# Four new order lists for the interleaved programs of a twelve-stage decoder kernel

### Which function is being tuned?

```python
for attn, xattn, ffn in LAYERS:          # 4 layers, 12 stages
    x = layernorm(x + attn(x))           # l0a: fp16-rounded, l1a: windowed, l2a: kernelized, l3a: linear
    x = layernorm(x + xattn(x, ctx))     # l0x: masked, l1x: gated, l2x: with a bias per head, l3x: two factors
    x = layernorm(x + ffn(x))            # l0f, l2f: routed experts; l1f, l3f: quantized MLPs
```

### What was edited?

Only the four strings in `ORDER` differ. Every program, step, tile, wait and load stays as it is; what changes is the sequence in which each engine takes the steps of the programs in flight. `l2x0*8` means eight steps of l2x0 in a row. All four lists are rewritten nearly throughout. The diff is cut here to the GpSimd list, and to the ends of layer 1 and the beginning of layer 2 on TensorE and VectorE:

```diff
 ORDER = {
     "tensor": """
...
-        l1x0*3 l1x1 l1x0*3 l1x1*3 l1x0 l1x1 l1x0 l1x1*2 l1x0 l1x1*4 l1f0 l1x1 l1f0 l1x1 l1x0*7 l1f1*2 l1x1*4
-        l1f0 l1x1*3 l1f1 l1f0 l1x0 l1f1 l1f2 l1x1 l1f2 l2a0 l1f3*2 l2a0 l1f2 l2a0 l1f2 l1f3 l2a0 l1f3 l2a0
-        l1f0 l2a0 l2a1 l2x0 l2a1 l1f1 l2x0 l2a1 l2x0 l2a1 l2x0 l2x1 l2a1 l2x0 l2a1 l2x1 l1f2 l2x0 l2x1 l2x0*2
+        l1f0 l1x1 l1f0 l1x1 l1x0*8 l1f1*2 l1x1*8 l1f0 l1f1 l1f0 l1f1 l1f2*2 l1f3*2 l1f0 l2a0*2 l1f2 l2a0
+        l1f2 l1f3 l2a0 l1f3 l2a0*2 l2x0 l1f1 l2x1 l2a1*2 l1f2 l1f3 l2a1 l2a0 l2x0*2 l2a1 l2x0 l2a1 l2x0 l2a1
...
     "gpsimd": """
-        l0x0*5 l0a0 l0x0 l0x1 l0a0 l0a1 l0x0 l0x1 l0x0 l0x1 l0a1 l0x0 l0x1 l0x0*2 l0x1*3 l0x0*2 l0x1*2
-        ternary*2 l0f0 l1a1 l0f0 l1a0*2 l0f1*2 l1a1 ternary l1x0 ternary l1a0 ternary*3 l1a1 l1a0 l1x0
-        ternary*2 l1a1 ternary l1x1 l1a0*2 l1x1 ternary*2 l1a1 ternary*3 l1x0 l1x1 l1a1 l1x0 l1f0*2 l1x1 l1f0
-        l1f1 l1f0 l1f1*2 l1x0 l1f1 l1f2 l1f0 l1x1 l1f2 l1f1 l1x0 l1x1 l1f0 l1f1 l1f3*2 l1f2 l1f3 l1f2*2 l1f3
-        l1f0 l2x0*2 l1f3 l2x0 l1f1 l1f2 l2x0 l1f3 l2x0 l2a0 l1f2 l1f3 l2x1 l2x0 l2a1 l2a0 l2x0 l2x1 l2x0 l2a1
-        l2x1 l2x0 l2x1*2 l2x0 l2x1 l2x0 l2x1 l2x0 l2x1 l2x0 l2x1 l3a0 l3a1 l2f0*2 l2f1 l3a0 l2f1 l3x0 l3a1
...
+        l0x0*5 l0a0*2 l0x0 l0x1*2 l0a1 l0x0 l0x1 l0a1 l0x0*3 l0x1 l0x0 l0x1*2 l0x0 l0x1*2 l0x0 l0x1 ternary
+        l0f0 l1a0 ternary*2 l1a0 l0f1 l0f0 l1a1 l0f1 l1a1 l1a0 l1a1 l1x0 l1a0 l1a1 ternary*8 l1x1 l1x0
+        ternary l1x1 l1a0 l1a1 ternary*2 l1a0 l1x0 l1x1 l1a1 l1x0 l1f0 ternary l1f0 l1x1 l1f0*2 l1f1*2
+        l1x0*2 l1f1*2 l1f2*3 l1f0 l1f1 l1x1*2 l1f0 l1f1 l1f3 l1f0 l1f1 l1f3*2 l1f2 l1f3 l2x0*2 l1f2 l2x0
+        l1f3 l1f2 l2x0 l1f3 l1f2 l1f3 l2a0*2 l2x0*2 l2x1 l2a1*2 l2x0 l2x1*2 l2x0*2 l2x1*2 l2x0*2 l2x1*2 l2x0
+        l2x1 l2x0 l2x1 l3a0 l3a1 l2f0*2 l2f1*2 l3x0 l3a0 l3a1 l3a0 l3a1 l3x0*2 l3x1 l3x2 l3x3 l3a0 l3a1 l3x1
...
     "vector": """
...
-        l1x1 l1f2 l1f0 l1f2 l1x0 l1f1 l1x1*2 l1f3 l1f2 l1f0 l1f1 l1f3*3 l1f2 l1f3 l1f2*2 l1f0 l1f2 l1f3 l2a0
-        l1f3*3 l2a0 l1f2 l2a0 l1f3 l1f2 l1f3 l2a0 l2a1 l2a0 l2x0 l2a1 l2x0 l2a1 l1f1 l2x1 l2x0*2 l2a1 l2x0*2
-        l1f2 l2a1 l2x0 l2x1 l2x0*2 l2x1*5 l2x0 l1f3 l2x1 l2x0*3 l2x1 l2x0*3 l2x1 l2x0 l2x1 l2a0 l2a1 l2x0
+        l1f1 l1f0 l1f3 l1f2 l1f1 l1f3*2 l1f2 l1f3 l1f2*2 l1f3 l1f2 l1f3 l2a0 l1f3*3 l2a0 l1f2 l2a0 l1f3 l1f2
+        l1f3 l2a0 l2a1 l2a0 l2a1 l2x0*2 l2a1 l2x0*2 l2a1 l2x0*2 l2a1 l2x0 l2x1*2 l2x0 l1f0 l1f1 l1f2 l1f3
+        l2a0 l2a1 l2x1*7 l2x0*6 l2x1 l2x0*5 l2x1 l2x0 l2x1*9 l2x0*2 l2x1*2 l2x0*2 l2x1 l2x0 l2x1 l2f0 l2x0
...
```

More of the change, by code:

```diff
@@ L130 @@
     "tensor": """
[L131 to L135, removed]
@@ L136 @@
-        l1a1*6 l1a0*2 l1a1 l1a0*5 l1a1 l1a0 l1a1*5 l1x0 l1a1 l1x0*3 l1x1 l1x0 l1x1*2 l1x0 l1a1 l1x0*2 l1x1
-        l1x0*3 l1x1 l1x0*3 l1x1*3 l1x0 l1x1 l1x0 l1x1*2 l1x0 l1x1*4 l1f0 l1x1 l1f0 l1x1 l1x0*7 l1f1*2 l1x1*4
-        l1f0 l1x1*3 l1f1 l1f0 l1x0 l1f1 l1f2 l1x1 l1f2 l2a0 l1f3*2 l2a0 l1f2 l2a0 l1f2 l1f3 l2a0 l1f3 l2a0
-        l1f0 l2a0 l2a1 l2x0 l2a1 l1f1 l2x0 l2a1 l2x0 l2a1 l2x0 l2x1 l2a1 l2x0 l2a1 l2x1 l1f2 l2x0 l2x1 l2x0*2
-        l2x1*3 l2x0*2 l2x1 l1f3 l2x0*3 l2x1 l2x0 l2a0 l2x0*5 l2x1*5 l2a1 l2x1 l2x0*2 l2x1*7 l2x0*5 l2x1 l2x0
@@ L141 @@
[L141 to L145, removed]
@@ L146 @@
-        l3x2 l3a1 l3x3 l3x2 l3x1 l3x0 l3x1 l3x3*2 l3x2 l3x1 l3x2*2 l3x0 l3x1 l3x3*2 l3x0 l3x2 l3x3 l3x0 l3x1
-        l3x0 l3x1 l3x3 l3x1 l3x2 l3x0 l3x1 l3x2 l3x0 l3x1 l3x2 l3x3 l3x2 l3x3 l3x2 l3x1 l3x3*3 l3f0*2 l3f1
-        l3f2 l3x2 l3f1 l3f3 l3f2 l3f3 l3f0 l3f1 l3f0 l3f2 l3x3 l3f0 l3f1*2 l3f2 l3f3 l3f2 l3f3*2""",
-    "scalar": """
[L150 to L165, removed]
@@ L166 @@
-    "gpsimd": """
-        l0x0*5 l0a0 l0x0 l0x1 l0a0 l0a1 l0x0 l0x1 l0x0 l0x1 l0a1 l0x0 l0x1 l0x0*2 l0x1*3 l0x0*2 l0x1*2
-        ternary*2 l0f0 l1a1 l0f0 l1a0*2 l0f1*2 l1a1 ternary l1x0 ternary l1a0 ternary*3 l1a1 l1a0 l1x0
-        ternary*2 l1a1 ternary l1x1 l1a0*2 l1x1 ternary*2 l1a1 ternary*3 l1x0 l1x1 l1a1 l1x0 l1f0*2 l1x1 l1f0
-        l1f1 l1f0 l1f1*2 l1x0 l1f1 l1f2 l1f0 l1x1 l1f2 l1f1 l1x0 l1x1 l1f0 l1f1 l1f3*2 l1f2 l1f3 l1f2*2 l1f3
-        l1f0 l2x0*2 l1f3 l2x0 l1f1 l1f2 l2x0 l1f3 l2x0 l2a0 l1f2 l1f3 l2x1 l2x0 l2a1 l2a0 l2x0 l2x1 l2x0 l2a1
-        l2x1 l2x0 l2x1*2 l2x0 l2x1 l2x0 l2x1 l2x0 l2x1 l2x0 l2x1 l3a0 l3a1 l2f0*2 l2f1 l3a0 l2f1 l3x0 l3a1
-        l3x0 l3x1 l3a0 l3x2 l3a1 l3x0 l3x3 l3x1 l3x2 l3x3 l3x0 l3x1 l3x2 l3a0 l3x3 l3a1 l3x0 l3x1 l3x0 l3x2
-        l3x1 l3x3 l3x2 l3x3 l3f0 l3x0 l3f1 l3x1 l3f0 l3f2 l3f1 l3f3 l3f2 l3f3 l3f0 l3x2 l3f1 l3f2 l3x3 l3f0
-        l3f3 l3f1 l3f2 l3f3""",
@@ L176 @@
-    "vector": """
[L177 to L185, removed]
-        l1x1 l1f2 l1f0 l1f2 l1x0 l1f1 l1x1*2 l1f3 l1f2 l1f0 l1f1 l1f3*3 l1f2 l1f3 l1f2*2 l1f0 l1f2 l1f3 l2a0
-        l1f3*3 l2a0 l1f2 l2a0 l1f3 l1f2 l1f3 l2a0 l2a1 l2a0 l2x0 l2a1 l2x0 l2a1 l1f1 l2x1 l2x0*2 l2a1 l2x0*2
-        l1f2 l2a1 l2x0 l2x1 l2x0*2 l2x1*5 l2x0 l1f3 l2x1 l2x0*3 l2x1 l2x0*3 l2x1 l2x0 l2x1 l2a0 l2a1 l2x0
[L189 to L199, removed]
@@ new lines @@
+        l0a0 l0a1 l0a0 l0x0 l0x1 l0a1 l0a0 l0a1 l0a0*2 l0x0 l0x1 l0a1 l0x0 l0a1 l0x0*2 l0x1 l0x0 l0x1*3 l0x0
+        l0x1 l0x0*2 l0x1 l0x0*4 l0x1*2 l0x0 l0x1 l0x0*2 l0x1*3 l0x0 l0x1 l0x0*4 l0x1*6 l0a0 l0a1 l0x0*10
+        l0x1*4 l0f0 l0x1*5 l0f0 l0x1 l0f0*3 l0f1*3 ternary*2 l0f0*2 l0f1*2 l0f0*2 l0f1*2 l0f0*2 ternary l0f1
+        ternary*2 l0f0 l0f1 ternary l0f0 ternary*2 l0f1 ternary l0f1 l1a0 l0f1 l1a0*3 l1a1 l0f1 l1a0 l1a1*3
+        l1a0*2 l1a1 l1a0*7 l1a1 l1a0*2 l1a1*5 l1a0 l1a1*5 l1a0*2 l1a1 l1a0*4 l1a1 l1a0 l1a1*5 l1a0 l1a1
@@ new lines @@
+        l1x0*4 l1x1 l1x0 l1x1*2 l1a1 l1x0*3 l1x1 l1x0*3 l1x1 l1x0*3 l1x1*2 l1x0 l1x1 l1x0 l1x1*3 l1x0 l1x1*4
+        l1f0 l1x1 l1f0 l1x1 l1x0*8 l1f1*2 l1x1*8 l1f0 l1f1 l1f0 l1f1 l1f2*2 l1f3*2 l1f0 l2a0*2 l1f2 l2a0
+        l1f2 l1f3 l2a0 l1f3 l2a0*2 l2x0 l1f1 l2x1 l2a1*2 l1f2 l1f3 l2a1 l2a0 l2x0*2 l2a1 l2x0 l2a1 l2x0 l2a1
+        l2x1 l2x0 l2a1 l2x1 l2x0*2 l2x1*5 l2x0*11 l2x1*4 l2x0*2 l2x1*9 l2x0*5 l2x1*2 l2x0*3 l2x1 l2x0 l2x1*5
+        l2x0 l2x1*2 l2f0*4 l2f1 l2f0*2 l2f1*3 l2f0*2 l2f1*2 l2f0*7 l2f1*2 l2f0 l2f1*5 l2f0*14 l2f1*2 l2f0*2
@@ new lines @@
+        l2f1*11 l2f0*2 l2f1*6 l3a0 l2f0 l2f1*3 l3a0*2 l3a1 l3a0 l3a1 l3a0 l3a1 l3a0 l3a1 l3a0 l3a1 l3a0*5
+        l3a1 l3a0 l3a1*2 l3a0 l3a1*4 l3a0 l3a1 l3a0 l3a1 l3x0 l3x1 l3x0 l3x1 l3a1*2 l3x0*2 l3x1*2 l3x0 l3x1
+        l3x2 l3x0 l3x2 l3x3*2 l3x0 l3x1 l3x2*2 l3x0 l3x2 l3x1 l3a0 l3a1 l3x1 l3x2 l3x3*2 l3x0*2 l3x3 l3x2
+        l3x0 l3x3 l3x2 l3x0 l3x1*2 l3x3*2 l3x2*2 l3x1 l3x2 l3x0 l3x1 l3x0 l3x3*2 l3x2 l3x0 l3x3 l3x1*2 l3x0
+        l3x3 l3x1 l3x0 l3x1 l3x2*2 l3x1 l3x3 l3x2 l3x3 l3x2*2 l3x3*3 l3f0 l3f1 l3f0 l3f1 l3f2 l3f3 l3f2 l3f3
@@ new lines @@
+        l3f0 l3f1 l3x0 l3x1 l3x2 l3x3 l3f0 l3f1 l3f0 l3f2 l3f3 l3f2 l3f3 l3f1 l3f2 l3f3""",
+    "scalar": """
+        l0a0 l0a1 l0a0 l0x0 l0x1 l0a0 l0a1*2 l0a0*2 l0a1 l0x0 l0a0 l0a1*2 l0x1 l0x0*3 l0x1 l0x0 l0x1 l0x0
+        l0x1 l0x0*2 l0x1 l0x0 l0x1 l0x0*2 l0x1*5 l0x0*9 l0x1*3 l0x0 l0x1*5 l0f0 l0x1*2 l0f0 l0x0 l0x1 l0f1
+        l0f0 l0f1 l0f0 l0f1 l0f0 ternary l0f1 l0f0 ternary*3 l0f1 ternary*4 l0f1 l0f0 l0f1 l1a0*4 l1a1
+        l1a0*3 l1a1*3 l1a0*9 l1a1 l1a0 l1a1*2 l1a0*2 l1a1*2 l1a0*2 l1a1*6 l1a0*2 l1a1*2 l1a0 l1x0 l1a1
+        l1a0*2 l1a1*3 l1a0*2 l1a1*2 l1a0*4 l1a1*2 l1a0*2 l1a1*8 l1x0 l1a0 l1a1*2 l1x0*3 l1x1 l1x0*2 l1x1
+        l1x0*3 l1x1 l1x0*4 l1x1 l1x0*2 l1x1 l1x0 l1x1*3 l1x0*4 l1x1*7 l1x0 l1x1*2 l1x0 l1x1 l1x0 l1x1*2
+        l1f0*2 l1x1 l1x0*4 l1x1*2 l1x0*4 l1f1 l1x0 l1f1 l1x1*9 l1f0 l1f1 l1x0 l1x1 l1f0 l1f2*2 l1f3 l2a0
+        l1f3 l2a0*2 l1f2 l2a0 l1f3 l1f1 l1f2 l1f3 l2a0 l2x0 l2x1 l2a1*3 l2x0 l2a1 l2a0 l2a1*2 l2x1 l2x0*8
+        l2x1 l2x0*2 l2x1*8 l2x0 l2x1 l2x0*3 l2x1*2 l2x0 l2x1*2 l2x0*3 l2x1 l2x0 l2x1*2 l2x0*2 l2x1*4 l2f0*2
+        l2f1 l2f0*2 l2f1 l2f0*2 l2f1 l2f0 l2f1*2 l2f0 l2f1*2 l2f0*7 l2f1 l2f0*2 l2f1*2 l2f0 l2f1*7 l3a0 l2f1
+        l3a1 l3a0 l3a1 l3a0*4 l3a1*4 l3a0*2 l3x0 l3x1 l3x0 l3a0 l3x0 l3a1 l3x1*2 l3a1 l3x0 l3x1 l3x2 l3x3
+        l3x2*2 l3x3 l3x2 l3x3 l3x0 l3x1 l3x0*2 l3x3 l3x0 l3x1*2 l3x2*3 l3x1 l3x3*3 l3x2 l3a1 l3x0 l3x3
+        l3x0*2 l3x1*2 l3x0 l3x1*2 l3x2*2 l3x3 l3x2 l3x0 l3x2 l3x3*3 l3f0 l3f1 l3x1 l3f0 l3f1 l3f2*2 l3f3*2
+        l3f0 l3x2 l3x3 l3f1 l3f0 l3f1 l3f2*2 l3f3*2""",
@@ new lines @@
+    "gpsimd": """
+        l0x0*5 l0a0*2 l0x0 l0x1*2 l0a1 l0x0 l0x1 l0a1 l0x0*3 l0x1 l0x0 l0x1*2 l0x0 l0x1*2 l0x0 l0x1 ternary
[4 more added lines that the diff above has]
+        l2x1 l2x0 l2x1 l3a0 l3a1 l2f0*2 l2f1*2 l3x0 l3a0 l3a1 l3a0 l3a1 l3x0*2 l3x1 l3x2 l3x3 l3a0 l3a1 l3x1
+        l3x2 l3x3 l3x0 l3x1 l3x2 l3x3 l3x0 l3x1 l3x0 l3x2 l3x1 l3x3 l3x2 l3f0 l3f1 l3x3 l3f2 l3x0 l3f3 l3x1
+        l3f0 l3f1 l3f2 l3f3 l3f0 l3f1 l3f2 l3x2 l3x3 l3f0 l3f1 l3f2 l3f3*2""",
@@ new lines @@
+    "vector": """
+        constants*3 l0x0 l0a0 constants l0a0*2 l0a1 l0a0 constants l0a0*3 constants l0a1*2 l0x1 l0a1 l0a0
+        l0a1 l0a0*2 l0a1*2 ternary*2 l0x0 l0a1 l0x0 l0a1*2 l0x0 l0x1 l0x0 ternary l0x1 l0x0 l0x1*3 ternary
```

(17 more changed lines are left out.)

### What did one profiled run look like?

One profiled execution on the slowest core, in us unless ns is written; L12 is line 12 of the kernel. 1 busy time (PEld: TensorE's weight loads), 2 busy tenths in 40 slices (PEclk: granted clock), 3 DMA queues, 4 the chain that ended last, 5 costly groups with the idle time before them and its releaser, 6 DMA issues.

```text
span 467.5 us, 8369 instructions; the slowest of 8 cores (460.0 to 467.5 us)
## 1 busy us (share of the span) xinstructions
PE 389.0 (83%) x2884; PEld 310.0 (66%) x2884; DVE 334.1 (71%) x955; ACT 233.1 (50%) x660; POOL 127.2 (27%) x223
## 2 busy tenths in 40 slices
PE   2388977989999899987468797899999999878845
PEld 2246556766878778866256554588988898866613
DVE  3987878767968666599885568455476465689787
...
GB/s 197 247 1 1 66 37 2 0 2 181 3 0 1 2 1 0 86 1 2 38 223 1 1 1 126 146 1 0 181 1 1 1 1 106 0 3 0 1 1 22
DMA packets 10239, 19.75 MB, mean 42 GB/s; under 512 B 2518, under 2 KB 6646, under 8 KB 9686
## 3 DMA queue, kind: packets, MB, share of 16 engines
...
...
## 4 chain that ended last, share of the span: by engine, by line
PE 58%; DVE 20%; ACT 11%; issue 5%; DMA 2%; POOL 1%; POOLq 1%; ACTq 1%; DVEq 1%; SPq 0%
PE bank L866 5%; PE bank L854 4%; PE bank L855 4%; PE bank L1129 4%; PE bank L1119 4%; PE bank L1216 4%; PE bank L1139 4%; PE bank L615 3%; PE bank L1160 3%; PE bank L1199 3%; PE bank L602 3%; ACT l1a_e L1295 2%; PE bank L632 2%; DMA w_rows<-in_rows 2%; PE bank L1177 2%
## 5 line engine op out<-in xcount | busy, mean ns | idle before, releaser
L899 ACT ACTIVATE l2f_sg<-bank 128x256 f32<-128x256 f32 x32 | 11.6, 382 | 25.7 <-PE bank L855 25.7
L948 DVE TENSOR_TENSOR l2f_h<-l2f_sg,bank 128x256 f32<-128x256 f32 x32 | 12.8, 418 | 15.0 <-ACT l2f_sg L899 14.8
L1295 ACT ACTIVATE l1a_e<-bank,l1a_top 128x128 f32<-128x128 f32 x64 | 18.1, 423 | 4.7 <-DVE l1a_top L1390 4.7
L855 PE MATMUL bank<-l2f_xT,l2f_w_l2f_w 128*128 128x256 f32 x64 | 19.9, 395 | 0.0
L854 PE MATMUL bank<-l2f_xT,l2f_w_l2f_w 128*128 128x256 f32 x64 | 19.7, 391 | 0.0
L866 PEld LDWEIGHTS bank<-l2f_w_l2f_w,l2f_h 128*128 128x128 f32 x128 | 18.3, 195 | 1.9 <-DVE l2f_h L948 0.5
L866 PE MATMUL bank<-l2f_w_l2f_w,l2f_h 128*128 128x128 f32 x128 | 18.8, 279 | 0.4 <-DVE l2f_h L948 0.3
L705 ACT ACTIVATE l2x_e<-l2x_e,l2x_top 128x77 f32<-128x77 f32 x64 | 16.7, 349 | 1.8 <-DVE l2x_top L742 1.7
L1392 DVE TENSOR_TENSOR l3a_w<-bank,w_const 128x512 f32<-128x512 f32 x16 | 10.2, 684 | 9.3 <-PE bank L1160 9.1
L1295 ACT ACTIVATE l1x_e<-bank,l1x_top 128x77 f32<-128x77 f32 x64 | 15.1, 365 | 3.0 <-DVE l1x_top L1390 3.0
L705 ACT ACTIVATE l0x_e<-bank,l0x_top 128x77 f32<-128x77 f32 x64 | 14.6, 357 | 2.9 <-DVE l0x_top L742 2.8
...
## 6 DMA issues: line engine op xcount, KB each, us to landing
...
```

What stands on the lines that cost most here:

```text
L855: pe.matmul(pu(c, p)[0:m, :], wu, res.xT[:, p, :], start=True, stop=True).then_inc(hidden_done[p], 1)
L1295: last = act.activation(e[:, p, h, :], scores_in(p, c)[:, h - h0, :], ACT.Exp, bias=top[:, p, h:h + 1])
```

### How long did it take before?

| | before |
|---|---|
| time, median of 3 runs | 469.05 us (467.51 to 470.56) |
| the profiled execution's span, slowest core (core 2) | 467.5 us (cores: 460.0 to 467.5) |
| mean granted TensorE clock of that core | 0.912 |
| PE busy, share of the span | 389.0 us, 83% |
| DVE busy | 334.1 us, 71% |
| ACT busy | 233.1 us, 50% |
| POOL busy | 127.2 us, 27% |
| chain that ended last, by engine | PE 58%, DVE 20%, ACT 11%, issue 5%, DMA 2%, POOL 1% |

### What happened to the run time?

The kernel now needs 2.2% more time.

The changed kernel took 479.76 us (median of 4 runs, 479.34 to 480.43) beside 469.81 us before (4 runs, 467.51 to 470.85): 1.022 times as long, 95% interval 1.0179 to 1.0262. The ratios in this text are estimated from the executions in which neither die ran slow, so they differ a little from the quotients of the medians. The three runs of before that are shown ahead of the prediction have their median at 469.05 us.

A forecast was written before the change was run, and what follows sets the result against it. It took the kernel as bound by the dependence chain through four engines, mostly PE (58%), then DVE (20%), none full. Terms 1.7 + 0.40 + 0.15 = 2.25 us off 469.05 gave 466.8 us, range 459 to 474 us.

The forecast's parts named there:

- DVE's delays under GpSimd's long operations: Hand-over from l1f to l2a and l2x, and writes of x: the change can remove these delays, 2.25 us at most.
- a rounding of the last quantized rows: DVE at the l1f hand-over: 2.19 us beside 0.49 us for the same instruction earlier, 1.7 us to win back.
- two long writes of x: Writes of 0.740 and 0.492 us against medians of 0.343 and 0.340: excesses of 0.40 and 0.15 us that could go.
- The effects of the rewritten lists cancel in the likeliest case: Hundreds of places on all engines, some tenths of a microsecond each: expected to cancel, adding nothing but setting the range.
- The strongest way to the slower side: Layer 1 to 2 hand-over: PE waits keep its clock low into l2x, 475 us; slower by over 1% had chance 0.20.

### Why was the prediction wrong?

**The main cause.** The new lists feed TensorE more thinly between 228 and 345 us, and its granted clock stays at the lower level (1.2 of 2.4 GHz) for about 30 us more. The same 2884 matmuls keep it busy for 392.8 us instead of 382.9 (medians over the cores), 9.9 of the 13.4 us by which the median span of the cores grew. The trigger that was isolated is the place of two steps in TensorE's list. With these two moved back, the first turn of x for l2a ahead of the last row group of l1f and the turn of x for l2x ahead of the products of l2a's second lane, the changed kernel took 471.9 us, 1.0076 times the kernel before, instead of 1.022 times (1.4 of 2.2 percentage points). With the second alone it took 474.3 us, 1.0106 times. With all steps between 198 and 276 us put back on all engines it took 469.1 us, 1.0037 times. The kernel before took 467.55 us beside the first and the third of these and 468.9 us beside the second.

**How the clock makes the loss.** The table gives, for the profiled execution of each kernel, the time at the lower level between 228 and 345 us, added up from the granted clock in the traces, TensorE's busy time and the span, each as the median over the eight cores. The last column is the ratio of the times of all executions:

| kernel | at the lower level | PE busy | span | time, ratio to before |
|---|---|---|---|---|
| before | 26 us | 382.9 | 462.2 | 1 |
| changed | 56 us | 392.8 | 475.6 | 1.022 |
| changed, one eviction order of ScalarE put back | 48 us | 390.0 | 471.8 | 1.017 |
| changed, both TensorE moves | 39 us | 387.2 | 467.7 | 1.008 |
| changed, second TensorE move | 36 us | 383.2 | 466.1 | 1.011 |
| changed, 228.5 to 276 us in the old order | 36 us | 384.9 | 466.1 | 1.011 |
| changed, 198 to 276 us in the old order | 37 us | 384.5 | 464.4 | 1.004 |
| before, both TensorE moves undone | 33 us | 384.9 | 463.6 | 1.003 |

The spans follow the time at the lower level closely, but not alone: four kernels with 36 to 39 us differ by 3.3 us in span.

The price can be read within one run, where all cores run one program. Here are two cores of the last kernel of the table, the view by stretches from 228 to 345 us, for core 1 and core 7 in this order:

```profile
228.00:345.00 117.00, 99.42 (x577) 78.55 (x578) 70.08 (x206) 54.85 (x154) 28.91 (x45) 0.77 0.23 72
...
228.00:345.00 117.00, 100.52 (x655) 80.94 (x655) 77.15 (x232) 56.18 (x159) 29.96 (x47) 0.88 0.22 70
```

```profile
core 1: 472.6 us, clock 0.899
...
core 7: 461.1 us, clock 0.929
```

11.5 us for 26 us more at the lower level, 0.44 us for each; over the whole span the same matmuls kept PE busy for 394.0 us on core 1 and 382.2 us on core 7, and that difference alone is 11.8 us. A line through the eight cores gives 0.43 in this run, 0.43 before and 0.40 after, and between 0.22 and 0.43 in the other five. With 0.22 to 0.43 the 30 us more of the changed kernel are an estimated 7 to 13 us; the core medians of the two profiled executions differ by 13.4 us, the slowest cores' by 10.6. That the clock carries most of the price is a reading of the traces; no run held the clock fixed while the order changed. The Trainium skill, in "TensorE: Matmul & The Clock Gate", Part 1, says that the array's default state is throttled and that "activity releases the throttle". The traces agree: in the changed kernel TensorE waited 1.51 us at the end of l1x, up to 212.98 us, the level fell at 214.5 us, and 16 matmuls took 3.32 us; with ScalarE's order put back there was no such wait and they took 2.05 us.

**"DVE's delays under GpSimd's long operations can be taken away, 2.25 us."** The prediction added up 1.7 us for a rounding of the last quantized rows beside a GpSimd clear, and 0.40 and 0.15 us for two long writes of x. Half right in kind, wrong in sum. The rounding fell from 2.19 to 1.06 us:

```profile
244.35 1.80 POOL L545 MEMSET l2x_eT<- 96x2048 f32 x1
...
245.37 1.06 DVE L1679 TENSOR_SCALAR l1f_q_t<-l1f_u,l1f_q_scale 128x512 f32<-128x512 f32 x1
```

But other DVE operations met other long GpSimd operations. This is the largest new delay in the changed kernel, the timeline of POOL and of DVE:

```profile
22.29 2.27 POOL L523 TENSOR_TENSOR l0x_kspread<-l0x_kT,w_const 128x1232 f32<-128x1232 f32 x1 [16.13 <-DVE bias_parts L2452]
...
22.97 1.87 DVE L442 TENSOR_TENSOR l0a_s<-l0a_s,l0a_top 128x256 f32<-128x256 f16 x1
```

The same operation took 0.69 us before, where it met only the end of that GpSimd operation. DVE's busy time went from 334.1 to 335.7 us (medians over the cores): in sum nothing of the term came. The 0.40 us of the write of x by l1a did not come either (longest 0.741 us after, 0.740 before); the 0.15 us of l2x's write did not (0.493 and 0.492).

**"The effects of the rewritten lists cancel in the likeliest case."** This is the step that failed: the sum put the effect of the new places at nothing, and it was 10 us. The prediction itself said that four rewritten lists weigh more than the 2.25 us, and then set their sum to zero. They didn't cancel: with the 78 us from 198 to 276 us put back in the old order 8.4 of the 10 us came back, and the likeliest case should have come from a reading of the lists there. One of the two places stands in the diff as `l1f2*2 l1f3*2 l1f0 l2a0*2` where `l1f2 l2a0 l1f3*2 l2a0` had stood.

**"The strongest way to the slower side: PE waits at the hand-over, the clock stays low into l2x, 475 us."** The mechanism fits the traces, with too small a price. It counted two or three groups of matmuls at 2.1 us each, 4 to 6 us. The lower level lasted 30 us longer, and all matmuls together took 9.9 us longer. A part of it lay outside the hand-over: the wait at the end of l1x went with some 0.5 points, within the noise of that run, and, in the kernel with 198 to 276 us put back, the six cores that were longer at the lower clock took 30.0 to 31.5 us through l2x where the other two took 27.2. The upper end of 474 us lay under this rival's own time of 475 us, though slower by over 1% had been given a chance of 0.20.

**What isn't settled.** The first of TensorE's two moves was not run alone; its 0.3 points are the difference of two runs whose intervals overlap. Whether the 1.6 us that stayed with 198 to 276 us in the old order are real, and what brings them, was not tried. And the two places cost at most 0.8% in the kernel before, so the full 1.4 points need the lateness that the other new lists bring. Which of their steps bring it is open; the trace names a candidate that no run tested. VectorE rounds the last row group of l1f, for which PE stood idle 5.14 us, 1.67 us after the start of the reciprocal that gives its scale (234.74 and 236.41 us), behind three operations on another row group; before, it came 0.20 us after it (231.52 and 231.72 us).
